# The routing weights of the second FFN's experts spread over the partitions by DMA through DRAM

### What does this kernel compute?

```python
def _L1_ffn_ref(x, Wg, bg, W1, b1, W2, b2):          # E = 8, D = 128, H = 512
    xf = x.reshape(-1, D)
    gate_logits = xf @ Wg + bg
    top_w, top_i = jax.lax.top_k(gate_logits, TOP_K)
    top_w = jax.nn.softmax(top_w, axis=-1)
    w_dense = jnp.sum(jax.nn.one_hot(top_i, E, dtype=xf.dtype) * top_w[..., None], axis=1)
    out = jnp.zeros_like(xf)
    for e in range(E):
        h = jax.nn.gelu(xf @ W1[e] + b1[e], approximate=False)
        out = out + w_dense[:, e:e + 1] * (h @ W2[e] + b2[e])
    return out.reshape(B, L, D)

def reference(x, adj, ...):
    x = x + _L0_gnn_ref(_layernorm(x, axis=-1), ...)
    x = x + _L0_ffn_ref(_layernorm(x, axis=-1)[None], ...)[0]
    x = x + _L1_gnn_ref(_layernorm(x, axis=-1), adj, ...)
    x = x + _L1_ffn_ref(_layernorm(x, axis=-1)[None], ...)[0]
    return x
```

### Which lines change?

The matmuls that spread the weights, their copies by ScalarE, and the split into high and low parts are taken out. The four transposes of the routing weights now come within `hidden(2)`, ahead of its third tile; `gate` has 8 columns a tile instead of 64, with nothing to be zeroed. ScalarE copies the transposed weights (8 partitions x 512, float32) to `wT`. The queue of SyncE stores them to `w_rows` in DRAM, waits, and loads each row on all 128 partitions of `wb`: row 0 first and alone, the other seven once it has landed. `weigh(e)` waits for the group of loads that has its row: 0, 1, 2 to 3, 4 to 7. `sel` keeps only the tile that the first FFN's bias uses, so that the load of `late` is 448 KB shorter and the copy to `sel` is 64 KB instead of 512.

```diff
@@ -49,7 +49,7 @@
                          ("ident", P), ("wq0", P), ("wk", D), ("wq", D), ("hb1", KT), ("fb1", E * KT),
                          ("wv", 2 * P)])
 N_LATE = _place(LATE, [("wo", D), ("w1", HID), ("wg0", KT * E), ("wkq", 2 * D), ("wg1", E), ("b2T", E), ("sum8", E), ("bg0", 1),
-                       ("sel", E * P)])
+                       ("sel", P)])
 ROWS = {}
 N_ROWS = _place(ROWS, [("bv", 2 * P), ("bo", D), ("bg1", E), ("iota", E), ("b2", D)])
 
@@ -152,7 +152,7 @@
         mask = sb("mask", [P, T, N], BF16)
         maskT = sb("maskT", [P, T, N], BF16)
         identb = sb("identb", [P, P], BF16)
-        sel = sb("sel", [P, E, P], F32R)
+        sel = sb("sel", [P, P], F32R)
         msgT = sb("msgT", [P, N])
         k_at = place()
         k_st = sb("k_st", [P, H, N], F32R)
@@ -201,8 +201,8 @@
         topf = sb("topf", [P, T, E])
         prob = sb("prob", [P, T, E])
         psum_ = sb("psum_", [P, T])
-        gate = sb("gate", [P, T, 64])
-        wT_st = sb("wT_st", [P, N], F32R)
+        gate = sb("gate", [P, T, E])
+        wT = sb("wT", [E, N])
         w01 = sb("w01", [P, T, 2])
         oh = sb("oh", [P, T, E])
         ss = sb("ss", [P, T, 2])
...
@@ -283,6 +283,10 @@
         ld_adj = [sem(f"ld_adj{t}") for t in range(T)]
         stacked = [sem(f"stacked{h}") for h in range(H)]
         pool_stacked = [sem(f"pool_stacked{h}") for h in POOL_HEADS]
+        WB_LOADS = [(0, 1), (1, 2), (2, 4), (4, E)]
+        spread = [sem(f"spread{a}") for a, _ in WB_LOADS]
+        spread_of = {e: (i, b - a) for i, (a, b) in enumerate(WB_LOADS) for e in range(a, b)}
+        w_rows = nc.dram_tensor("w_rows", (E, N), F32, kind="Internal").ap()
         ld_chunks = [sem(f"ld_chunks{i}") for i in range(len(LOADS))]
 
         block = ctx.enter_context(nc.Block())
@@ -405,7 +409,7 @@
             sp.wait_ge(S["mask_made"], T)
             load_chunk(sp, SLOTS)
             sp.wait_ge(S["ld_late"], 16)
-            sp.dma_start(sel[:, :, :].rearrange("p e m -> p (e m)").bitcast(F32), l_("sel")).then_inc(S["sel_made"], 16)
+            sp.dma_start(sel[:, :].bitcast(F32), l_("sel")).then_inc(S["sel_made"], 16)
 
             sp.wait_ge(S["sb_mm"], STEPS * 2)
             for c in range(EARLY_CHUNKS, 19):
@@ -413,6 +417,14 @@
             sp.wait_ge(S["pv1"], 4)
             for c in range(19, N_CHUNKS):
                 load_chunk(sp, c)
+
+            sp.wait_ge(S["w_st"], 1)
+            sp.dma_start(w_rows, wT[:, :]).then_inc(S["w_stored"], 16)
+            sp.wait_ge(S["w_stored"], 16)
+            for e in range(E):
+                sp.dma_start(wb[:, e, :], w_rows[e].partition_broadcast(P)).then_inc(spread[spread_of[e][0]], 16)
+                if e == 0:
+                    sp.wait_ge(spread[0], 16)
             sp.wait_ge(S["out_made"], 1)
             store(sp, 0)
 
@@ -423,9 +435,7 @@
             nc.gpsimd.memset(negm[:, :, :], 0.0)
             nc.gpsimd.memset(mx[:, :, :, :], LEAST_MAX)
             nc.gpsimd.memset(f_sb[:, :, D:D + 1], 2.0)
-            nc.gpsimd.memset(f_sb[:, :, D + 1:D + 2], 0.0)
-            nc.gpsimd.memset(gate[:, :, :], 0.0)
-            nc.gpsimd.memset(wT_st[:, :].bitcast(F32), 0.0).then_inc(S["zeroed"], 1)
+            nc.gpsimd.memset(f_sb[:, :, D + 1:D + 2], 0.0).then_inc(S["zeroed"], 1)
 
             steps = {"n": 0}
 
...
@@ -836,20 +843,15 @@
                         act.wait_ge(S["h_act"], i + 1)
                         nc.scalar.copy(high[:, c, :], whole[:, c, :]).then_inc(S["h_hi_a"], 1)
 
-            def broadcast_copy(e):
-                act.wait_ge(S["wb_mm"], e + 1)
-                nc.scalar.copy(wb[:, e, :], ps[:, 6 + (e + 1) % 2, :]).then_inc(S["wb_made"], 1)
-
-            def second_broadcast_copy():
-                broadcast_copy(1)
+            def weights_copy():
+                act.wait_ge(S["w_tr"], 1)
+                nc.scalar.copy(wT[:, :], ps[0:E, 6, :]).then_inc(S["w_st"], 1)
 
             hidden(0, {1: logits1_copy})
             hidden(1, {1: logits1_tanh})
-            hidden(2)
+            hidden(2, {1: weights_copy})
             for e in range(3, E):
-                hidden(e, {0: first_broadcast_copy, 3: second_broadcast_copy} if e == 3 else {})
-                broadcast_copy(e - 1)
-            broadcast_copy(E - 1)
+                hidden(e)
 
             act.wait_ge(S["out_made"], 2)
             store(act, 1)
@@ -1231,20 +1233,15 @@
                 nc.vector.tensor_tensor(oh[:, :, :], oh[:, :, :], w01[:, :, 1:2].to_broadcast([P, T, E]), ALU.mult)
                 then(nc.vector.tensor_tensor(prob[:, :, :], prob[:, :, :], w01[:, :, 0:1].to_broadcast([P, T, E]),
                                              ALU.mult))
-                for b in (0, BLOCK):
-                    last = nc.vector.tensor_tensor(gate[:, :, b:b + E], prob[:, :, :], oh[:, :, :], ALU.add)
-                last.then_inc(S["gate1"], 1)
-
-            def weights_split():
-
-                dve.wait_ge(S["w_tr"], 1)
-                then(nc.vector.tensor_copy(wT_st[0:64, :], ps[0:64, 6, :]))
-                b = slice(BLOCK, 2 * BLOCK)
-                nc.vector.tensor_tensor(wT_st[b, :], ps[b, 6, :], wT_st[b, :], ALU.subtract).then_inc(S["w_st"], 1)
+                nc.vector.tensor_tensor(gate[:, :, :], prob[:, :, :], oh[:, :, :], ALU.add).then_inc(S["gate1"], 1)
+
+            def weights_spread(e):
+                i, count = spread_of[e]
+                dve.wait_ge(spread[i], 16 * count)
 
             def weigh(e):
                 dve.wait_ge(S["y_mm"], e + 1)
-                dve.wait_ge(S["wb_made"], e + 1)
+                weights_spread(e)
                 if e >= 3:
                     dve.wait_ge(S["acc_made"], e - 2)
                 dst = acc[:, :] if e == 0 else part[:, e % 2, :]
...
@@ -1279,7 +1275,7 @@
             nc.vector.tensor_tensor(acc[:, :], acc[:, :], part[:, E % 2, :], ALU.add).then_inc(S["acc_made"], 1)
 
             dve.wait_ge(S["y_half"], 1)
-            dve.wait_ge(S["wb_made"], E)
+            weights_spread(last_e)
             nc.vector.scalar_tensor_tensor(out=part[:, last_e % 2, front], in0=ps[:, 5, front],
                                            scalar=l_("b2T", last_e, E), in1=wb[:, last_e, front],
                                            op0=ALU.add, op1=ALU.mult).then_inc(S["part_made"], 1)
@@ -1532,7 +1528,7 @@
                                 xT_hi[:, half_cols(hf)], xT_lo[:, half_cols(hf)], True, True).then_inc(S["h0_mm"], 1)
 
             def expert_bias(t, half):
-                mm(ps[:, TILE_BANK[t] + half, :], sel[:, 0, :], bd_st[:, half * EH * D:(half + 1) * EH * D], True, False)
+                mm(ps[:, TILE_BANK[t] + half, :], sel[:, :], bd_st[:, half * EH * D:(half + 1) * EH * D], True, False)
 
             def experts_tile(t, after):
 
...
@@ -1800,18 +1796,11 @@
                     last = mm(ps[:, bank, 0:D], low[:, c, tok(t)], w_v[:, 0, tok(c)], False, c == KT - 1)
                 last.then_inc(S["y_half"], 1)
 
-            def broadcast_weights(e):
-
-                if e >= 2:
-                    pe.wait_ge(S["wb_made"], e - 1)
-                mm(ps[:, 6 + (e + 1) % 2, :], sel[:, e, :], wT_st[:, :]).then_inc(S["wb_mm"], 1)
-
-            def first_broadcast():
-                pe.wait_ge(S["w_st"], 1)
-                broadcast_weights(0)
-
-            def second_broadcast():
-                broadcast_weights(1)
+            def weights_turned():
+                pe.wait_ge(S["gate1"], 1)
+                for t in range(T):
+                    last = nc.tensor.transpose(ps[0:E, 6, tok(t)], gate[:, t, :], ident)
+                last.then_inc(S["w_tr"], 1)
 
             for c in (1, 2, 3, 0):
                 hidden_by_half(0, c)
@@ -1824,17 +1813,10 @@
             mm(ps[0:2 * E, 6, :], wg1_st[:, :], xT_lo[:, :], False, True).then_inc(S["lg1_mm"], 1)
             hidden(1, {1: logits1_back})
             expert_out(0)
-            hidden(2)
-            pe.wait_ge(S["gate1"], 1)
-            for t in range(T):
-                last = nc.tensor.transpose(ps[0:64, 6, tok(t)], gate[:, t, :], ident)
-            last.then_inc(S["w_tr"], 1)
+            hidden(2, {2: weights_turned})
             expert_out(1)
             for e in range(3, E):
-                hidden(e, {1: first_broadcast, 3: second_broadcast} if e == 3 else {})
-                broadcast_weights(e - 1)
-                if e == E - 1:
-                    broadcast_weights(e)
+                hidden(e)
                 expert_out(e - 1)
 
 
@@ -1878,9 +1860,8 @@
     wv[:, :, 0:DH] = g["L0_gnn_Wv"].T.reshape(D, H, DH)
     bv[:, 0:DH] = g["L0_gnn_bv"].reshape(H, DH)
     bv[:, ONES_COL] = 1.0
-    sel = np.zeros((P, E, P), f)
-    for e in range(E):
-        sel[e, e] = sel[BLOCK + e, e] = 1.0
+    sel = np.zeros((P, P), f)
+    sel[0] = sel[BLOCK] = 1.0
 
     sum8 = np.zeros((P, E), f)
     sum8[0:E] = sum8[E:2 * E] = np.eye(E, dtype=f)
...
```

(9 more changed lines are left out.)

### What did one profiled run look like?

The page is one execution under the profiler, slowest core; times in us unless marked ns, Lnnn a source line. Parts: engine busy times, 40 slices in busy tenths (PEclk is TensorE's granted clock), DMA queues, the critical chain, the costliest instruction groups (busy, mean ns, idle before and its releaser), DMA issues.

```text
span 153.9 us, 2682 instructions
## 1 busy us (share of the span) xinstructions
PE 145.8 (95%) x854; PEld 109.6 (71%) x854; DVE 116.0 (75%) x330; ACT 97.5 (63%) x196; POOL 89.2 (58%) x126
## 2 busy tenths in 40 slices
PE   7898899999998999999999999989999999999991
PEld 2246576556685678887778988577888888888890
DVE  3779799768564279759989962627998999998973
ACT  3267669358589885279434367659894876876900
POOL 8879999969997999699578370530000033213030
PEclk9999999999999999999999999999999999999999
DMA  4997749996001965000000000000000000000002
GB/s 168 331 266 199 159 94 348 340 273 242 11 0 34 296 215 211 0 0 0 6 0 0 0 0 4 0 0 0 0 2 6 0 0 0 0 0 0 4 0 68
DMA packets 6925, 12.61 MB, mean 82 GB/s; under 512 B 1088, under 2 KB 1984, under 8 KB 6848
## 3 DMA queue, kind: packets, MB, share of 16 engines
q1 hardware_dynamic: 6224, 11.86, 24.9%
q0 software_dynamic: 288, 0.30, 0.9%
q10 hardware_dynamic: 400, 0.30, 0.7%
HBM read 10.22 MB, written 0.26 MB: 68 GB/s over the span
## 4 chain that ended last, share of the span: by engine, by line
PE 59%; POOL 11%; DMA 8%; DVE 7%; SPq 6%; ACT 3%; issue 3%; POOLq 1%; DVEq 0%; ACTq 0%
PE ps L1305 57%; DMA w_raw<-in_chunks 6%; SPq L328 5%; POOL w_lo L453 2%; POOL w_lo L454 2%; DMA x_sb<-in_x 2%; POOL w_hi L450 2%; POOL root L442 2%; POOL bd_st L514 2%; ACT big L829 1%; SPq L316 1%; DVE w_hi L1210 1%; DVE xn L894 1%; POOLq L120 1%; POOL w_adj L508 1%
## 5 line engine op out<-in xcount | busy, mean ns | idle before, releaser
L476 POOL TENSOR_TENSOR o_sb<-o_sb,part 128x512 f32<-128x512 f32 x5 | 6.9, 1382 | 39.4 <-DVE part L1251 33.3
L926 DVE CUSTOM_DVE_ANT_0 ps<-ps,mask 128x512 f32<-128x512 f32 x32 | 22.1, 702 | 5.3 <-PE ps L1305 5.1
L829 ACT ACTIVATE big<-ps,early_sb 128x512 f32<-128x512 f32 x32 | 20.7, 682 | 7.1 <-PE ps L1305 7.1
L606 ACT ACTIVATE big<-ps 128x1024 f32<-128x1024 f32 x16 | 16.4, 1026 | 6.6 <-PE ps L1305 6.3
L1305 PE MATMUL ps<-q_st,k_st 128*128 128x256 f32 x64 | 18.3, 374 | 0.0
L1305 PE MATMUL ps<-k_st,q_st 96*128 96x512 f32 x32 | 14.2, 455 | 1.7 <-DVE mx L926 1.1
L1305 PE MATMUL ps<-maskT,identb 128*128 128x512 bf16 (+3 forms) x42 | 15.0, 357 | 0.0
L1305 PE MATMUL ps<-w_hi,h_hi 128*128 128x512 f32 (+1 forms) x36 | 14.1, 391 | 0.0
L1210 DVE TENSOR_TENSOR h_lo<-big,h_hi 128x512 fp32r<-128x512 f32 x16 | 12.6, 811 | 1.2 <-ACT h_hi L837 0.9
L1305 PE MATMUL ps<-w_lo,h_hi 128*128 128x512 f32 (+1 forms) x36 | 13.2, 367 | 0.0
L1305 PEld LDWEIGHTS ps<-q_st,k_st 128*128 128x128 f32 x64 | 12.5, 195 | 0.8
(11 more groups left out here) (267 smaller groups left out, 406.7 us busy)
## 6 DMA issues: line engine op xcount, KB each, us to landing
w_raw<-in_chunks SPq DMA_DIRECT2D x12, 256.0 KB, 6.9
adj_sb<-in_adj SPq DMA_DIRECT2D x4, 256.0 KB, 4.9
k_raw<-in_chunks SPq DMA_DIRECT2D x4, 256.0 KB, 3.2
big<-in_chunks SPq DMA_DIRECT2D x4, 256.0 KB, 3.1
late_sb<-in_late SPq DMA_DIRECT2D x1, 988.5 KB, 8.0
sel<-late_sb SPq DMA_DIRECT2D x1, 512.0 KB, 9.7
q_raw<-in_chunks SPq DMA_DIRECT2D x2, 256.0 KB, 4.6
early_sb<-in_early SPq DMA_DIRECT2D x1, 387.0 KB, 3.2
```

What stands on the lines that cost most here:

```text
L606: nc.scalar.activation(big[:, 2 * h:2 * h + 2, :], ps[:, b:b + 2, :], ACT.Exp, scale=DH ** -0.5)\
L829: nc.scalar.activation(whole[:, c, :], ps[:, (c + 1) % 4, :], ACT.Gelu, bias=e_("fb1", i, E * KT)).then_inc(S["h_act"], 1)
L926: nc.vector.tensor_tensor_reduce(out=ps[:, n % 2, :], in0=ps[:, n % 2, :], in1=mask[:, t, :], scale=1.0, scalar=-3e38, op0=ALU.add, op1=AL ...
```

### How long did it take before?

| what | value |
|---|---|
| time, median of 3 runs | 155.54 us (155.25 to 155.56) |
| profiled execution, its own time | 155.69 us |
| profiled execution, its span | 153.9 us |
| granted TensorE clock | 1.00 of full speed, in every slice |
| TensorE busy | 145.8 us, 95% |
| VectorE busy | 116.0 us, 75% |
| ScalarE busy | 97.5 us, 63% |
| GpSimd busy | 89.2 us, 58% |
| TensorE in the chain that ended last | 59% |
| moved by DMA | 12.61 MB |

### Did it help?

Faster: a run takes 1.1% less time than it did.

The changed kernel took 153.69 us (median of 4 runs, 153.47 to 153.97) against 155.39 us of the kernel before (4 runs, 155.12 to 155.56) on the same chip: ratio 0.9888, 95% interval 0.9854 to 0.9922, so 1.7 us or 1.1% faster. The profiled execution took 153.97 us, and its span is 152.2 us (before 153.9).

What follows compares the result with a forecast made beforehand. TensorE, working without a gap, was taken to bound the last layer, with the tail hanging on ScalarE, VectorE and GpSimd. 155.54 - 1.5 + 0.15 - 0.1 gave about 154.1 us, range 153.4 to 155.1.

Steps and rivals of the forecast that it cites:

- 1.5 for the broadcasts: Last layer: eight broadcast matmuls removed from TensorE, 0.23 us each, 1.86 us in all, of which 1.5 us reaches the end.
- 0.15 for a stall: Third expert's second product: TensorE may wait for the first weighing, fed through DRAM; 0.15 us allowed.
- 0.1 for the front: Smaller load in front may shorten GpSimd's 1.21 us wait for a chunk; 0.1 us gain counted.
- a little of the rest: Last two broadcasts, behind the last expert's first product: a little comes back beyond the 1.4 us of the six ahead.
- the strongest way to the other side: 128 reads of one DRAM row take 6 us, not 2.7; TensorE stalls some 3 us, time about 156.5; slower given 0.08.
- Just in time: Third expert: first row lands at 118.4 to 118.7 us; its second product needs the weighing to begin by 118.9.
- softmax work binds there: At GpSimd's 1.21 us wait for a chunk, softmax work also binds, so only 0.1 us gain was counted.

### Why was the prediction right, and where its terms were off?

The forecast was 154.1 us, from 155.54 less 1.5 for the broadcasts, plus 0.15 for a stall, less 0.1 for the front. Measured were 153.69 us against 155.39, 1.7 us less where 1.44 was forecast. In the first profile of the changed kernel 1.35 us of it lie in the last layer (1.5 less 0.15 were forecast) and 0.39 us ahead of it.

**The main cause: six matmuls off an engine that had no gap.** In the last layer of the kernel before, TensorE ran without a pause, and a broadcast of the weights, a matmul that puts one expert's row of weights on all partitions, took 0.23 us of it. With six matmuls of their shape put back where the first six broadcasts stood, and nothing behind them, the last layer took 43.36 us from the transposes of the logits to those of the sum, against 41.96 in the changed kernel and 43.31 before. That is the 1.35 us, and it leaves nothing for the freed ScalarE and VectorE: ScalarE's wait for TensorE ahead of its gelus after 120 us just grew from 5.1 to 6.3 us. In a second profile of the changed kernel the layer took 42.19 us, so 1.12 us less than before; the 0.23 us between the two are a pause that the new path made, told below.

**The last two broadcasts were worth nothing.** The prediction said that the tail hangs on ScalarE, VectorE and GpSimd behind the last expert's first product, and counted 1.4 us and "a little of the rest", 1.5 in all. With these two alone put back, they took up the 0.37 us in which TensorE waits for the sum, and the last layer stayed at 41.96 us; with the six others put back and these two not, it took 43.36 us, as before the change (43.31). The time of the kernel with the two put back, 154.08 us and a ratio of 0.9923 (0.9894 to 0.9953), is too wide to tell their price; the traces show it, with one execution each. The mechanism held; the little of the rest is none. That 0.1 us too much and the 0.15 us for a stall that the first profile doesn't have nearly cancel, which is luck.

**The new path was timed rightly, link by link.** The new path is ScalarE's copy, a store to DRAM, and loads of one row each on all partitions. Forecast were the end of the copy at about 113.7, the store's landing at 115.5 to 115.7 and the first row of weights at 118.4 to 118.7, all on the clock of before. The layer starts 0.39 us earlier in the changed kernel (the logits' transposes at 105.06 for 105.45); with that added, its copy ends at 113.6, its loads are issued at 115.35 and the weighing starts at 118.57. The load took 3.1 to 3.2 us rather than 2.7, and the copy and store made up for it. So the strongest way to the other side, 6 us for the load, did not come. Its price was too low, though: 3 us of stall instead of 0.15 make 156.9 us by the forecast's own terms and not 156.5, and the clock that is lost behind a stall (next paragraph) comes on top.

**"Just in time" was right as well.** In one profile of the changed kernel TensorE did not wait at all; in another, where the loads went out 2.11 us after the store instead of 1.77, it paused and the last layer was 0.23 us longer. The 0.15 us allowed for lies between. With the transposes and the copy behind the third expert's first product the path came 2.3 us later, the kernel took 157.92 us, 1.4% more than before, and its last layer in the trace 3.8 us more than the changed kernel's: 2.1 us from a stall of TensorE, with 1.94 us of idle time, and 1.7 us from a halved clock behind it. So placing the transposes within the product is not a detail: with them behind it, the same change is a loss.

**The front was the term that was mis-sized: 0.1 us forecast, 0.39 us in the trace, and 0.8 us in another trace of the same kernel.** The front is all that lies ahead of the last layer's logits. The prediction saw GpSimd's wait of 1.21 us for a chunk of weights, but held that softmax work binds there. The chain of waits of the kernel before says otherwise. GpSimd is on it without a break from that chunk to the power of the first norm, and then VectorE's scaling, for which TensorE waited 0.49 us:

```profile
23.47 9.54 DMA w_raw<-in_chunks
33.01 0.08 issue
33.09 0.63 POOL w_hi L450
...
44.81 2.36 POOL bd_st L514
...
47.80 0.71 POOL root L442
...
48.61 0.36 DVE xn L894
48.97 0.04 issue
49.01 0.58 PE ps L1456 x2
```

In the changed kernel's chain the same stretch is TensorE's alone. With the load put back to its full size the kernel took 154.66 us, and the first norm's transposes came at 48.81 us, against 48.04 to 48.43 in five profiles with the short load. So the shorter load is worth 0.4 to 0.8 us by the traces, and 0.6 to 0.9 us by the times. Why only 0.39 us show against the kernel before in the first trace: a VectorE subtraction in the first FFN took 1.31 us beside two GpSimd subtractions, and TensorE waited 0.48 us for it. VectorE's line of the changed kernel, then GpSimd's, then TensorE's:

```profile
72.14 1.31 DVE L977 TENSOR_TENSOR h_lo<-part,h_hi 128x256 fp32r<-128x256 f32 x1
```

```profile
71.72 0.75 POOL L463 TENSOR_TENSOR w_big<-big,w_big 128x256 fp32r<-128x256 f32 x1
72.42 0.74 POOL L464 TENSOR_TENSOR w_big<-big,w_big 128x256 fp32r<-128x256 f32 x1
```

```profile
73.50 0.73 PE L1301 MATMUL ps<-w_hi,h_lo 128*128 128x512 f32 x2 [0.48 <-DVE h_lo L977]
```

In the kernel before the same subtraction got through in 0.6 us. With GpSimd made to wait until VectorE's four subtractions were done, they took 1.43 us together instead of 2.31, TensorE did not wait, and that part of the first FFN took 8.22 us instead of 9.00; whether that makes the kernel faster in the median stays open.

The Trainium skill, "SBUF — State Buffer", section "SBUF: two separate sides", says that VectorE and GpSimd share one pair of ports, and that whichever operation starts first keeps it to its end while the other fully blocks, if VectorE's has two SBUF inputs and GpSimd's reads SBUF. The traces agree with the lock: VectorE's subtraction has two such inputs, `part` and `h_hi`, and GpSimd's read `big` and `w_big`; it took 1.31 us where both GpSimd operations went first and 0.41 to 0.43 us where there was none beside it. But the order of the starts doesn't settle the second turn: GpSimd's second operation starts in the record 0.28 us after VectorE's (72.42 and 72.14) and still went ahead of it here, while in three other profiles VectorE came between the two.

What stays open: how much of the front's gain comes from the two fills that GpSimd no longer does. With the load alone put back the first norm came at 48.81 against 49.01 before, 0.2 us between one profile of each; two profiles of the changed kernel differ by as much (48.04 and 48.26), so no gain from the fills is shown, and they were not tried alone.

### What carries over to other kernels?

Count what a matmul is worth only up to where the tail lets go of TensorE: here six of eight counted in full in the traces and two not at all. The detour through DRAM took 5.3 to 5.9 us from the start of the copy to the first use (112.61 to 118.18 in the first profile), so start such a one that much ahead of the first use, by a place in the queue of the engine that makes the data, and price a miss with the clock that may be lost behind the stall, not with the stall alone. And before writing off a wait of an engine that is not the bottleneck, follow the chain of waits from it: GpSimd at 58% busy set the start of the first FFN.

### What did the runs show of the hardware?

In the kernel with the transposes moved behind the third expert's first product, a stall with 1.94 us of idle time on TensorE, after more than 10 us of unbroken matmuls, was followed by matmuls at half the full clock (1.2 of 2.4 GHz): 0.43 us from start to start instead of 0.23, until about 127.9 us, and the granted clock over 124 to 128 us was 0.57. The lost clock cost 1.7 us (ten matmuls in 3.94 us instead of 2.28) beside the 2.1 us of the stall. The same trace shows it once more: behind 1.52 us of idle time before 16.92 us the granted clock was 0.73 from 18 to 19 us and 0.50 from 19 to 21, where in the changed kernel's trace, with 0.18 us of idle time at that place, it was 1.00. It isn't certain to come: of the five other executions of that kernel four had a mean granted clock of 0.988 or 0.989 and one of 1.000, which was at least 1.7 us faster than those four. The pauses of 0.37 and 0.48 us in the changed kernel's trace were not followed by a lower clock while TensorE still worked.

The way through DRAM varied from one profile to the next: from the issue of the 16 KB store to that of the loads which waited for it took 1.47 to 2.11 us over seven profiles, and the first weighing began 5.3 to 5.9 us after the start of the copy.

The collision of VectorE with GpSimd in the first FFN (VectorE's low part of the hidden units beside GpSimd's of a weight chunk) came out in two ways from the same start, over seven profiles, all but the one where GpSimd was made to wait. In each of them VectorE's subtraction began 0.41 or 0.42 us after GpSimd's first one. In four of the seven it then lasted 1.30 to 1.33 us, through GpSimd's second one as well; in three (the kernel before, the changed one with two matmuls more at its end, and one of the changed kernel's own two) it lasted about 0.6 us, and GpSimd's second took 0.92 to 0.94 us instead of 0.74. The stretch of the first FFN is 9.00 us in the one case and 8.28 in the other, with nothing between. From one profile of each kernel 0.7 us of this would have passed for an effect of the change.
